# A two-layer graph network on a 10000x10000 adjacency: 128x512 tiles, a finer triangle, stored split features, and GpSimd on part of the splitting

**Profile.** One profiled execution on the slowest core, in us unless ns is written; L12 is line 12 of the kernel. 1 busy time (PEld: TensorE's weight loads), 2 busy tenths in 40 slices (PEclk: granted clock), 3 DMA queues, 4 the chain that ended last, 5 costly groups with the idle time before them and its releaser, 6 DMA issues.

```text
span 2466.5 us, 32243 instructions
## 1 busy us (share of the span) xinstructions
PE 2423.4 (98%) x9692; PEld 1762.9 (71%) x9692; DVE 2116.9 (86%) x2151; ACT 1098.4 (45%) x1313; POOL 176.2 (7%) x149
## 2 busy tenths in 40 slices
PE   8999999999999999999999999999999999999998
PEld 5555566656766776877877877778567877787877
DVE  6999989888989898999999978879458888888887
ACT  2222233322433343444444433434236776776765
POOL 0101011100110011010010000000000000000000
PEclk9999999999999999999999999999999999999999
DMA  7888877787677677666566554655599999999997
GB/s 278 315 306 315 299 289 272 289 290 279 234 268 268 231 259 266 212 242 239 207 247 235 189 213 159 249 206 200 204 356 373 381 387 384 376 384 371 385 367 286
DMA packets 107689, 697.41 MB, mean 283 GB/s; under 512 B 12374, under 2 KB 15318, under 8 KB 107620
## 3 DMA queue, kind: packets, MB, share of 16 engines
q1 hardware_dynamic: 93456, 660.72, 73.0%
q0 software_dynamic: 6080, 20.49, 2.5%
q10 hardware_dynamic: 8084, 15.37, 1.8%
HBM read 681.16 MB, written 15.36 MB: 282 GB/s over the span
## 4 chain that ended last, share of the span: by engine, by line
PE 82%; DMA 9%; DVE 4%; issue 3%; ACT 2%; SPq 0%; DVEq 0%; ACTq 0%; POOL 0%; POOLq 0%
PE z L769 24%; PE z L780 18%; PE z L781 18%; PE z L782 18%; DMA adj<-in_adj_t 9%; DVE adj_low L629 3%; ACT adj_high L444 1%; PE ps_s L820 1%; PE z L870 1%; PE ps_r L794 1%; PE ps_d L802 1%; DMA bu<-in_b_user 1%; DVE normed L702 0%; PE ps_h L789 0%; PE ps_u L789 0%
## 5 line engine op out<-in xcount | busy, mean ns | idle before, releaser
L444 ACT ACTIVATE adj_high<-adj 125x1000 fp32r<-125x1000 f32 x912 | 919.1, 1035 | 983.7 <-DMA adj<-in_adj_t 476.3
L629 DVE TENSOR_TENSOR adj_low<-adj,adj_high 125x1000 fp32r<-125x1000 f32 x912 | 1054.7, 1195 | 166.4 <-ACT adj_high L444 157.9
L672 DVE TENSOR_TENSOR acc<-acc,adj 125x2000 f32<-125x2000 f32 x360 | 804.8, 2235 | 37.5 <-DMA adj<-in_adj_t 34.4
L780 PE MATMUL z<-adj_high,h_high 125*128 125x500 f32 x1312 | 545.7, 416 | 13.1 <-DVE adj_low L629 12.0
L782 PE MATMUL z<-adj_low,h_high 125*128 125x500 f32 x1312 | 510.3, 389 | 0.0
L781 PE MATMUL z<-adj_high,h_low 125*128 125x500 f32 x1312 | 510.2, 389 | 0.0
L769 PE MATMUL z<-adj,h_whole 125*128 125x500 f32 x1024 | 444.5, 583 | 0.0
L780 PE MATMUL z<-adj_high,s_high 125*128 125x500 f32 x960 | 375.1, 391 | 4.5 <-DVE adj_low L629 4.5
L781 PE MATMUL z<-adj_high,s_low 125*128 125x500 f32 x960 | 372.9, 388 | 0.0
L782 PE MATMUL z<-adj_low,s_high 125*128 125x500 f32 x960 | 372.8, 388 | 0.0
L769 PEld LDWEIGHTS z<-adj,h_whole 125*128 125x128 f32 x1024 | 192.2, 190 | 201.6 <-issue 197.7
(11 more groups left out here) (103 smaller groups left out, 1104.9 us busy)
## 6 DMA issues: line engine op xcount, KB each, us to landing
adj<-in_adj_t SPq DMA_DIRECT2D x640, 1000.0 KB, 6.2
x_in<-in_x POOLq DMA_DIRECT2D x40, 250.0 KB, 3.7
part_dram<-part ACTq DMA_DIRECT2D x20, 250.0 KB, 4.7
x_dram<-x ACTq DMA_DIRECT2D x20, 250.0 KB
part<-part_dram POOLq DMA_DIRECT2D x20, 250.0 KB, 6.1
x<-x_dram POOLq DMA_DIRECT2D x20, 250.0 KB, 7.1
out_dram<-normed ACTq DMA_DIRECT2D x20, 250.0 KB
adj<-in_item_t SPq DMA_DIRECT2D x4, 1000.0 KB, 7.1
```

The source lines that it names most:

```text
L444: act.activation(adj_high[ring % RING][:, :], adj_sb[p % SLOTS][0:ROWS, half * HALF:(half + 1) * HALF], ACT.Copy).then_inc(highs_made, 1)
L629: dve.tensor_tensor(adj_low[ring % RING][:, :], adj_sb[p % SLOTS][0:ROWS, half * HALF:(half + 1) * HALF], adj_high[ring % RING][:, :].bitc ...
L672: dve.tensor_tensor(acc[0:ROWS, :], acc[0:ROWS, :], adj_sb[p % SLOTS][0:ROWS, :], ALU.add).then_inc(row_sums, 1)
L780: pe.matmul(z[:, 0:BLOCK], tile(high, i, c), a_high[:, at], start=starts and c == 0, stop=False)
```

**Old kernel.**

| what | value |
|---|---|
| time of the profiled execution, its span | 2466.5 us |
| TensorE matmul busy | 2423.4 us (98%) |
| VectorE busy | 2116.9 us (86%) |
| ScalarE busy | 1098.4 us (45%) |
| GpSimd busy | 176.2 us (7%) |
| granted TensorE clock, full speed | 9 in all 40 slices (9 is 90% or more) |
| HBM read | 681.16 MB |
| chain that ended last, by engine | PE 82%, DMA 9%, DVE 4%, issue 3%, ACT 2% |

**Task.**

```python
def gnn(user_feat, item_feat, adj, W_item, b_item, W_user, b_user):   # layer 1
    h = item_feat @ W_item.T + b_item
    return relu(adj @ h + user_feat @ W_user.T + b_user)

def conv(x, adj, W, b):                                                # layer 2
    adj = adj + eye(N)
    d = adj.sum(axis=1) ** -0.5                                        # inf -> 0
    return (d[:, None] * adj * d[None, :]) @ (x @ W.T + b)

x = x + gnn(maximum(layernorm(x), 0), items, adj, ...)
x = x + conv(maximum(layernorm(x), 0), adj, ...)
```

**Change tried.** The kernel is rebuilt on chunks of 128 rows and row blocks of 512 (the 20th has 272). The unit of load, rounding, low part and row sum is now half a block pair, 128x1024 f32, with 7 load buffers in place of 4 of twice that size. The triangle is finer: the layer-2 features of block b-1 are used from block b on, up to 16 of them, and the second pass reads 216 pairs of (partly smaller) blocks. All h features are kept split; `NATIVES` says how many pairs per row block stay native (47 in all, none in the second pass). The row sum `acc` lies in PSUM. TensorE makes both products with the high part before it waits for the low part. All loops are unrolled. In the first 14 row blocks GpSimd makes the low part of every odd split unit, after the low part before it is done.

```diff
@@
-ROWS = 125
+P = 128
 CHUNKS = 4
-BLOCK = ROWS * CHUNKS
-SECTION = 4
-SLOTS = 4
-PARTED = 12
-HELD = [6, 8, PARTED, PARTED, PARTED]
-FRESH = [(), (), (), (12, 13, 14, 16), (12, 13, 14, 16)]
+BLOCK = P * CHUNKS
+UNITS = 40
+UNIT = 2 * BLOCK
+RAW = 7
 RING = 4
+HELD = 16
+NATIVES = [11, 10, 8, 6, 5, 4, 2, 1, 0, 0, 0, 0, 0, 0, 0, 0, 0, 0, 0, 0]
+SHARED = 14
+NATIVE_ORDER = list(range(18, 7, -1))
...
+def known(b):
+    return min(b, HELD)
...
+def all_units():
...
+    for phase in (1, 2):
+        for b in range(BLOCKS):
+            for g in column_blocks(b) if phase == 1 else range(known(b), BLOCKS):
+                split = phase == 2 or g not in native_blocks(b)
+                for u in (2 * g, 2 * g + 1):
+                    pool = split and phase == 1 and b < SHARED and u % 2 == 1 and u < UNITS - 1
...
+        acc = bank("acc", UNIT)
...
 # sync: the loads
+                    before = PLAN[t.at - RAW]
+                    if before.phase == 1:
+                        sp.wait_ge(row_sums, before.at + 1)
+                    if before.split:
+                        wait_low(sp, before)
                     else:
+                        sp.wait_ge(natives_used, before.n + 1)
+                sp.dma_start(raw(t), adj_of(t)).then_inc(raw_in[t.slot], 16)
...
 # gpsimd
+            def take_low(t):
+                pool.wait_ge(highs_made, t.n + 1)
+                if t.n >= RING:
+                    pool.wait_ge(lows_used, t.n - RING + 1)
+                before = SPLITS[t.n - 1]
+                if not before.pool:
+                    pool.wait_ge(lows_made, before.m + 1)
+                pool.tensor_tensor(low(t), raw(t), high(t).bitcast(F32), ALU.subtract).then_inc(pool_lows, 1)
...
 # vector, first pass
+                    if t.split and not t.pool:
+                        take_low(t)
+                    if k == 0 and b:
+                        fold_sums(b - 1)
+                    row_sum(t, k)
...
+            def row_sum(t, k):
+                dve.wait_ge(raw_in[t.slot], landed(t.loads))
...
+                    dve.wait_ge(row_sums, t.at)
+                    dve.tensor_tensor(acc[0:t.rows, 0:t.cols], acc[0:t.rows, 0:t.cols], raw(t), ALU.add).then_inc(
+                        row_sums, 1)
...
 # tensor, first pass
+                    pe.wait_ge(highs_made, t.n + 1)
+                    last = high_products(z1, (h_high, h_low), t, t.parts[0], starts)
...
+                    if t.second:
+                        last = high_products(z2, (s_high, s_low), t, t.parts[0], starts2)
+                    last.then_inc(highs_used, 1)
+                    wait_low(pe, t)
+                    if not early:
+                        last = low_products(z1, (h_high, h_low), t, t.parts[0], ends)
+                    if t.second:
+                        last = low_products(z2, (s_high, s_low), t, t.parts[0], ends2)
+                    last.then_inc(lows_used, 1)
```

More of the change, by code:

```diff
@@ L39, in done, with landed @@
     return n + 1
-def stored(n):
-    return 16 * (n + 1)
-def loaded(n):
+def landed(n):
     return 16 * n
[L52 to L66, removed]
@@ L69, in halves_until, with width @@
[L69 to L101, removed]
+def width(b):
+    return BLOCK if b < LAST else REST
@@ new lines, in chunks, with spans, native_blocks, g @@
+def chunks(b):
+    return [(c, P) for c in range(CHUNKS)] if b < LAST else [(0, P), (1, P), (2, EDGE)]
+def spans(b):
+    return [(P, 0, CHUNKS * F)] if b < LAST else [(P, 0, 2 * F), (EDGE, 2 * F, 3 * F)]
+def known(b):
+    return min(b, HELD)
+def native_blocks(b):
+    return NATIVE_ORDER[:NATIVES[b]]
+@dataclass
+class Unit:
+    at: int
+    phase: int
+    b: int
+    u: int
+    split: bool
+    n: int
+    second: bool
+    pool: bool
+    m: int
+    @property
+    def g(self):
+        return self.u // 2
+    @property
+    def rows(self):
+        return EDGE if self.u == UNITS - 1 else P
+    @property
+    def parts(self):
+        return [CHUNKS_OF_ALL - 1] if self.u == UNITS - 1 else [2 * self.u, 2 * self.u + 1]
+    @property
+    def cols(self):
+        return len(self.parts) * width(self.b)
+    @property
+    def slot(self):
+        return (PIECES + self.at) % RAW
+    @property
+    def loads(self):
+        return (PIECES + self.at) // RAW + 1
+    @property
+    def ring(self):
+        return self.n % RING
@@ new lines, in lead, with column_blocks @@
+def lead(b, g):
+    if g in native_blocks(b):
+        return 34 - 23
+    return (54 if g < known(b) else 27) - 46
+def column_blocks(b):
+    last = [b - 1 if 1 <= b <= HELD else 0]
+    left = [g for g in range(BLOCKS) if g not in last]
+    fresh = [g for g in left if g >= known(b)]
+    first = ([g for g in fresh if g in native_blocks(b)] or fresh)[:1]
+    left = [g for g in left if g not in first]
+    share = sum(lead(b, g) for g in left) / len(left)
+    out, have = list(first), 0
+    for i in range(len(left)):
+        best = min(left, key=lambda g: (abs(have + lead(b, g) - share * (i + 1)), g))
@@ L102, in column_blocks @@
         left.remove(best)
-        lead += tensor_lead(best, section)
+        have += lead(b, best)
         out.append(best)
     return out + last
[L108 to L124, removed]
@@ L127, in natives_before @@
[L127 to L137, removed]
+def all_units():
+    out = []
+    splits = natives = 0
+    taken = [0, 0]
+    for phase in (1, 2):
[4 more added lines that the diff above has]
+                    pool = split and phase == 1 and b < SHARED and u % 2 == 1 and u < UNITS - 1
+                    out.append(Unit(len(out), phase, b, u, split, splits if split else natives,
+                                    phase == 2 or g < known(b), pool, taken[pool]))
+                    taken[pool] += split
+                    splits += split
+                    natives += not split
+    return out
@@ L138, in gnn_two_layers @@
+PLAN = all_units()
+SPLITS = [t for t in PLAN if t.split]
+FIRST_PASS = [[t for t in PLAN if t.phase == 1 and t.b == b] for b in range(BLOCKS)]
+SECOND_PASS = [[t for t in PLAN if t.phase == 2 and t.b == b] for b in range(BLOCKS)]
+SUMMED = sum(t.phase == 1 for t in PLAN)
+def gnn_two_layers(nc, x, adj_main, adj_edge, adj_rest, adj_corner, item_t, w_item_t, b_item4, w_user_t, b_user,
+                   w_out_t, b_out4, out):
     ctx = ExitStack()
@@ L172, in gnn_two_layers @@
+        adj_sb = [sb(f"adj{i}", [P, UNIT]) for i in range(RAW)]
+        ident = sb("ident", [P, P])
+        ones_col = sb("ones_col", [P, 1])
+        minus_half = sb("minus_half", [P, CHUNKS])
         wu = sb("wu", [F, F])
@@ L235, in gnn_two_layers @@
         h_low_made = sem("h_low_made")
-        held_high = sem("held_high")
-        held_low = sem("held_low")
-        block = ctx.enter_context(nc.Block())
-        def first_pass(eng, body):
-            cuts = sorted({0, 1, PARTED, PARTED + 1} | {SECTION * q for q in range(1, SECTIONS + 1)})
[L245 to L250, removed]
@@ L276, in whole_block @@
-        def whole_block(features, i):
-            return features[:, i * CHUNKS * F:(i + 1) * CHUNKS * F]
-        def h_of(i):
-            return whole_block(s_whole, later_whole(i)) if i in LATER else h_tmp[i % 2]
-        def second_loads(t, v, p):
-            return loads_before(v) + (v + 1) * (t - SECTION * v) + p // SLOTS
+        whole_in = [sem(f"whole_in{i}") for i in range(len(h_tmp))]
+        raw_in = [sem(f"raw_in{i}") for i in range(RAW)]
+        highs_made = sem("highs_made")
@@ new lines, in gnn_two_layers, with chunk, whole_of, adj_of @@
+        STAGES_DMA = ("xu_in", "xr_in", "x1_stored", "part_stored", "s_stored", "s_back", "out_stored")
+        S = {n: sem(n) for n in STAGES + STAGES_DMA}
+        block = ctx.enter_context(nc.Block())
+        def chunk(features, j):
+            return features[:, j * F:(j + 1) * F]
+        def whole_of(g):
+            k = NATIVE_ORDER.index(g)
+            i = HELD - 1 - k // 2
+            return (s_high, s_low)[k % 2][:, i * CHUNKS * F:(i + 1) * CHUNKS * F].bitcast(F32)
+        def adj_of(t):
+            if t.b < LAST:
+                return adj_main[t.b, t.u] if t.rows == P else adj_edge[t.b]
+            return adj_rest[t.u] if t.rows == P else adj_corner
@@ L288, in _, with raw, high, low @@
+        def raw(t):
+            return adj_sb[t.slot][0:t.rows, 0:t.cols]
+        def high(t):
+            return adj_high[t.ring][0:t.rows, 0:t.cols]
+        def low(t):
+            return adj_low[t.ring][0:t.rows, 0:t.cols]
+        def wait_low(eng, t):
+            eng.wait_ge(pool_lows if t.pool else lows_made, t.m + 1)
+        def second_at(e):
+            return (s_high, s_low, e * CHUNKS * F) if e < HELD else (h_high, h_low, (e - HELD) * CHUNKS * F)
         @block.sync
@@ new lines, in _ @@
+            for b in range(BLOCKS):
+                for k, t in enumerate(FIRST_PASS[b]):
+                    if k == 4:
+                        power(rstd["u"], var["u"], "u_var", "u_rstd", b)
```

(184 more changed lines are left out.)

900 lines of the change are left out of this document (374 added, 526 removed).

**After the run.** The kernel now needs 2.4% less time.

The changed kernel takes 2405.65 us (2403.12 to 2408.85), against 2466.3 us for the kernel before in the same runs: ratio 0.9756, 95% interval 0.9742 to 0.977. It is faster, inside the forecast range and 14 us under the forecast time.

The account below looks back on a forecast made before the run. It took TensorE to bound the first pass before, and loads the second, TensorE close behind. After: first pass 1727 + 42 start + 25 overlap = 1795 us, second 625, together 2420 us; range 2345 to 2510.

Parts of the forecast that it names:

- the forecast's way of counting: First pass: a VectorE low part of 1024 columns costs 1.22 us; each block costs its larger engine's time, 1727 us in all.
- The condition that had to hold: First pass: GpSimd's subtraction, estimated at 2.3 us, must fit beside the two row sums of a pair, 2.45 us.
- The rival: First pass: GpSimd takes about 3.3 us, holding VectorE's next low part 0.85 us per pair; 2530 us total; slower given 0.22.
- its price of 110 us: First pass: 0.85 us of holding for each of 219 pairs, less the slack of later blocks, about 110 us.
- 42 + 1131: First pass: 42 us for the start, splitting 20 blocks of features, plus 1131 for the larger engine in blocks 0 to 13.
- The 25 us added for imperfect overlap: First pass: 25 us on top of 1727 for the larger engines and 42 for the start, giving 1795.
- blocks 14 to 18 wait for VectorE: First pass, without GpSimd's help: VectorE takes 106 us a block, against TensorE's 103 in blocks 16 to 18.
- The mis-sized term: Second pass: 625 us forecast, above TensorE's 605, with VectorE at 575 and loads at 564 close together.
- its price of 0.232 us for a matmul of 512 columns: TensorE's assumed cost per 512 columns, 0.232 us, giving 1665 us of TensorE work in the first pass.

**Why the prediction was right.**

**The outcome.** The forecast was 2420 us (range 2345 to 2510), with a first pass of 1795 and a second of 625; 2405.65 was measured. The rebuilt kernel is 61 us faster (ratio 0.9756, 0.9742 to 0.977) because it takes work from TensorE, and because GpSimd keeps VectorE from taking all of that back. By the number of matmuls and their cadence (0.227 us split, 0.84 native) TensorE's products cost about 2300 us before and 2140 after. The second pass collects its part in full: 720.5 to 605.0 us. The first does not: it grew from 1746.0 to 1796.3 us, paced for the most part by VectorE; where GpSimd helps and both layers' products are many (1000 to 1200 us), TensorE is nearly always busy, 197.6 of 200 us.

**GpSimd is what makes the rebuild pay.** With every low part on VectorE the same kernel took 2529.2 us, 2.6% slower than before, its first pass ending at 1921.5. The 219 subtractions on GpSimd are worth 124 us, twice the net gain. By the forecast's way of counting (1.22 us for 1024 columns on VectorE, and in each block the larger engine) they should have been worth 243 us. But 1.22 us is the length of a record; starts are 1.133 us apart, and GpSimd's help has a price of its own, below.

**The condition that had to hold, held.** The sum needed GpSimd's subtraction to fit beside the two row sums of a pair, 2.45 us. It took 2407 ns, and those two row sums occupied 2.47. That these were 2.45 by the forecast is partly luck: it took twice a record of 1.22, and the true sum is 1.34 for the first, since the second waits for it, and 1.13 for the second. The rival (3.3 us, VectorE held 0.85 us a pair, 2530 us) did not come. The Trainium skill, "GPSIMD Engine Reference", section 3.1, gives 4497 ns for an f32 addition of 2048 columns; halved, an estimate of 2.25 us, and this trace is 7% above it.

**But GpSimd did hold VectorE, a little.** Operations of VectorE that read two tensors in SBUF and began beside a subtraction of GpSimd's did not end before it: 4 columns took 1.53 us, and never more than 0.16 with no low part on GpSimd. Row sums, with one operand in PSUM, were not held. By the mean lengths of their records the held operations are some 65 us longer in all than with no low part on GpSimd. With GpSimd's subtraction halved to 1295 ns these 65 us fall to some 11, and the kernel took 2374.9 us, 31 less. Not all of the 31 need be the holding: TensorE's own wait for GpSimd's low parts fell from 34.6 to 2.3 us in the same run, and no run separates the two. This part of the rival was real, at under a third of its price of 110 us. "SBUF — State Buffer" of the Trainium skill, "SBUF: two separate sides", states just this rule, an exclusive lock between GpSimd and a VectorE operation with two SBUF inputs. The trace agrees where GpSimd began first: two VectorE operations of 4 columns ended 0.02 us after GpSimd's, and two low parts, begun 0.85 and 0.21 us before GpSimd's end, both ended 1.08 us after it.

**First pass, 1795 us forecast, 1796 measured: right by errors that cancel.** Start and blocks 0 to 13 were put at 42 + 1131 = 1173 us and ended at 1214.8. That is 42 us late, although VectorE's operation is cheaper than forecast, by some 70 us over these blocks (800 operations at 0.09 us). Three costs that the forecast did not have outweighed this. The held operations are the first. Second, a row sum right behind another starts 1.34 us after it (2.56 us for two, less a record of 1.22), not 1.13, since it waits for it: 0.21 us for each of up to 219 pairs, 46 us at most. Third, at each block end VectorE stands some 4 us until ScalarE, which itself waits for TensorE's last product, has copied half of the row sum: 47.6 us up to here, 81.6 over all 20 ends. These are sums over VectorE; where TensorE was the slower engine they did not all reach the kernel's time. The rest, blocks 14 to 19, was put at 596 and took 581.5. The 25 us added for imperfect overlap happened to close the account; that 1795 met 1796 is luck. That blocks 14 to 18 wait for VectorE was right: with GpSimd making low parts in all 20 blocks the kernel took 2388.9 us, 17 less, and TensorE, then busy 199.54 of 200 us in these blocks, is the floor behind it.

**Second pass, 625 forecast, 605 measured: right in direction, wrong about what binds it.** The prediction took the loads for the bound before ("the loads run at 382 GB/s with a DMA share of 0.99") and TensorE as close behind. Halving the bytes of the second pass of the kernel before took it from 720.5 to 699.5 us only. After the change, halving the bytes left the total as it was (2402.5 us) and took the second pass from 605.0 to 599.8. So the loads held 21 us before and 5 after, 16 of the 115.5 us gained; with half of the bytes on both sides the gain is still 99.7 us. That is TensorE's work, as the count says: 663 us of products before and about 570 after. The mis-sized term is the 20 us that the forecast put on top of TensorE's 605 because three engines lay close together: TensorE alone set the pace, and the pass took 605.0. That TensorE's own term fits so well is again in part luck: its price of 0.232 us for a matmul of 512 columns was some 11 us too high over 2487 of them (they take 0.2275), so what stands between the products must have taken about as much more than was forecast.

**The finer triangle** is worth 42 us: with steps of four blocks the kernel took 2447.3 us. Its 252 matmuls cost 57.6 us in the second pass and 11.8 in the first, where TensorE mostly had slack beside VectorE. The other part of TensorE's saving, fewer native products and fewer, wider tiles, was not run by itself, and neither were the row sum in PSUM and the order of TensorE's products (both with the high part first).

**What to carry to other kernels.**

When TensorE's work is cut, look at which engine paces each stage before counting the gain: here 160 us of it brought 61, and 124 more would have been lost had a third engine not taken part of VectorE's work. Here GpSimd's work fitted beside VectorE operations that have one operand in PSUM; place those with two SBUF inputs, even of four columns, where GpSimd is idle. A DMA share of 0.99 does not show that loads bind: halve the bytes and see.

**What the runs showed of the hardware.**

- VectorE's records of 128x1024 f32 operations last 1.22 us, but independent ones start every 1.133 us; one that waits for its forerunner starts 1.34 us after it.
- A GpSimd subtraction took 2407 ns for 1024 columns and 1295 ns for 512.
- A VectorE operation with two SBUF operands that starts beside a GpSimd subtraction ends no earlier than that (1.53 us for 4 columns, 0.15 with no subtraction on GpSimd), and one of 1024 columns 1.08 us after it, begun 0.85 or 0.21 us before GpSimd's end. With one operand in PSUM it is not held (1227 ns on average over 722 row sums, 1225 with no low part on GpSimd).
- An f32r matmul of 512 columns starts every 0.227 us, as one of 500 columns does: the last 12 columns were free. Why, no run here tells.
- The DMA engines at a share of 1.01 and 395 GB/s hardly slowed TensorE: with 210 GB/s the total was the same and the second pass 5 us shorter.
